# Selective-scan tower on one core: the step sizes' sum moved to TensorE, a fourth fed step in each unit, preparation products reordered

### What does this kernel compute?

```python
def mamba_block(x, inproj, convw, convb, xproj, dtw, dtb, Alog, Dp, outw):
    xi, z = jnp.split(x @ inproj.T, 2, axis=-1)
    ...  # causal convolution of xi over time
    xi = jax.nn.silu((xc + convb[None, :, None]).transpose(0, 2, 1))
    dbc = xi @ xproj.T
    delta = jax.nn.softplus(dbc[..., :DTR] @ dtw.T + dtb)
    Bm = dbc[..., DTR:DTR + N]
    Cm = dbc[..., DTR + N:]
    A = -jnp.exp(Alog)
    dA = jnp.exp(delta[..., None] * A)
    bx = (delta * xi)[..., None] * Bm[:, :, None, :]
    def step(h, t):
        da, b_, c = t
        h = da * h + b_
        return (h, jnp.einsum('bdn,bn->bd', h, c))
    ...
    y = ys.transpose(1, 0, 2) + Dp * xi
    return y * jax.nn.silu(z) @ outw.T
```

### What does the change do?

The sum softplus = relu + log part (`dl = dl + scr_c`) was one GpSimd operation in slot 7. Now TensorE adds the two as products with the identity into the two banks in slots 7 and 8, and ScalarE copies the result back in slots 8 and 9; the store of `dl` moves from slot 8 to slot 10. Every unit but the first now has four fed steps (3, 7, 11, 15), where three (3, 7, 11) were, and the first has two (11, 15) where it had one; the last unit had four already. The gate product moves from slot 8 to slot 2, in place of two products there whose result nobody read; its copy goes to a buffer that stands free (`z_raw`). The B products move from slots 6 and 7 to 9 and 10, the C products from 10 and 11 to 11 and 12. In slot 13 the low part's product is put ahead of the sum over states.

```diff
-PER_BLOCK = 29
+PER_BLOCK = 33
...
-FED, FED_LAST = (3, 7, 11), (3, 7, 11, 15)
+FED, FED_LAST = (3, 7, 11, 15), (3, 7, 11, 15)
...
-K_XI, K_DT, K_DP, K_OUT, K_B, K_Z, K_MS, K_C, K_LO = range(9)
+K_XI, K_DT, K_Z, K_DP, K_OUT, K_DL, K_B, K_MS, K_C, K_LO = range(10)
...
         def pool_share(eng, ops, unit, s):
             b, w = unit[1], unit_no(unit)
-            if s == 7:
-                eng.wait_ge(dt_log, w + 1)
-                eng.wait_ge(dl_stored, 16 * w)
-                ops.tensor_tensor(dl, dl, scr_c, ALU.add).then_inc(dt_made, 1)
             if s == 10:
-                eng.wait_ge(dt_made, w + 1)
+                eng.wait_ge(prep_read, prep_no(unit, K_DL, 1))
                 eng.wait_ge(uu_stored, 32 * w)
                 ops.tensor_tensor(uu, dl, xi[b], ALU.mult).then_inc(u_made, 1)
...
-                if s == 8:
-                    sp.wait_ge(dt_made, w + 1)
+                if s == 10:
+                    sp.wait_ge(prep_read, prep_no(unit, K_DL, 1))
                     sp.dma_start(dl_hbm[b], dl).then_inc(dl_stored, 16)
...
             def silu_of_gate(unit):
                 act.wait_ge(prep_read, prep_no(unit, K_Z, 1))
-                nc.scalar.activation(sz[unit[1]], sz[unit[1]], ACT.Silu).then_inc(z_ready, 1)
+                raw = sz[0] if isinstance(unit[0], int) and unit == (0, 0) else z_raw
+                nc.scalar.activation(sz[unit[1]], raw, ACT.Silu).then_inc(z_ready, 1)
...
+                if s == 2:
+                    if isinstance(i, int) and unit == (0, 1):
+                        act.wait_ge(stack_moved, 64)
+                    act.wait_ge(z_ready, w)
+                    for half, src in enumerate((low_bank, p_bank)):
+                        act.wait_ge(prep_mm, prep_no(unit, K_Z, half))
+                        nc.scalar.copy(z_raw[:, half * H:(half + 1) * H], src[:, :]).then_inc(prep_read, 1)
...
-                for kind, dst, half, src, at in ((K_B, brep[b], 0, low_bank, 7), (K_B, brep[b], 1, low_bank, 8),
-                                                 (K_C, crep[b], 0, p_bank, 11), (K_C, crep[b], 1, p_bank, 12)):
+                if s in (8, 9):
+                    half = s - 8
+                    act.wait_ge(prep_mm, prep_no(unit, K_DL, half))
+                    nc.scalar.copy(dl[:, half * H:(half + 1) * H], (low_bank, p_bank)[half][:, :]).then_inc(prep_read, 1)
+                for kind, dst, half, src, at in ((K_B, brep[b], 0, low_bank, 10), (K_B, brep[b], 1, p_bank, 11),
+                                                 (K_C, crep[b], 0, p_bank, 12), (K_C, crep[b], 1, p_bank, 13)):
...
-                if s == 9:
-                    for half, src in enumerate((low_bank, p_bank)):
-                        act.wait_ge(prep_mm, prep_no(unit, K_Z, half))
-                        nc.scalar.copy(sz[b][:, half * H:(half + 1) * H], src[:, :]).then_inc(prep_read, 1)
...
+                if s == 2:
+                    if b == 0:
+                        pe.wait_ge(wz_scaled, 2 * i + 2)
+                    for half, dst in enumerate((low_bank, p_bank)):
+                        gate_product(unit, half, dst, 1 if b and not half else 2)
...
-                if s == 2:
-                    pe.wait_ge(prep_read, prep_no(unit, K_XI, 1))
-                    for _ in range(2):
-                        nc.tensor.matmul(low_bank[:, :], ident, xi[b][:, 0:H], start=True, stop=True)
...
+                if s in (7, 8):
+                    half = s - 7
+                    n, dst = prep_no(unit, K_DL, half), (low_bank, p_bank)[half]
+                    pe.wait_ge(dt_log, w + 1)
+                    pe.wait_ge(prep_read, n - (1 if half == 0 and isinstance(i, int) and i == 0 else 2))
+                    nc.tensor.matmul(dst[:, :], ident, dl[:, half * H:(half + 1) * H], start=True, stop=False)
+                    nc.tensor.matmul(dst[:, :], ident, scr_c[:, half * H:(half + 1) * H], start=False, stop=True) \
+                        .then_inc(prep_mm, 1)
+                if s in (9, 10):
+                    half = s - 9
...
+                if s in (11, 12):
+                    half = s - 11
...
                     last.then_inc(prep_mm, 1)
+                    if s == 13:
+                        sum_states((i, 0) if b else (i - 1, 1), 2, 0)
...
-                if s >= 5 and s % 4 in (1, 2) and cur is not None:
+                if s >= 5 and s % 4 in (1, 2) and cur is not None and not (s == 13 and nxt is not None):
                     sum_states(cur, s // 4 - 1, s % 4 - 1)
```

More of the change, by code:

```diff
@@ L77 @@
 SECOND_AT, PREP_AT = {0: (0,), 1: (1,), 2: (2,), 3: (3,), 4: (4,), 5: (5,)}, {
-    5: (0,), 6: (1,), 7: (3, 4, 5), 8: (6, 7, 8)}
+    5: (0,), 6: (1, 2), 7: (3, 4), 8: (5, 6, 7, 8)}
 DIRECT = 4
-FED, FED_LAST = (3, 7, 11), (3, 7, 11, 15)
+FED, FED_LAST = (3, 7, 11, 15), (3, 7, 11, 15)
 DUMMIES = 6
 Q = H // 2
-K_XI, K_DT, K_DP, K_OUT, K_B, K_Z, K_MS, K_C, K_LO = range(9)
+K_XI, K_DT, K_Z, K_DP, K_OUT, K_DL, K_B, K_MS, K_C, K_LO = range(10)
 YZ = 0
@@ L114, in fed_no @@
 def fed_no(unit, s):
-    return 6 * unit[0] + (3 * unit[1] - 1 + FED_LAST.index(s))
+    return 8 * unit[0] + (4 * unit[1] - 1 + FED_LAST.index(s))
 def fed_turn(unit, s):
@@ L123, in fed_turn @@
         return 0, 4 * unit[0] + (2 * unit[1] + k // 2)
-    return 1, 2 * unit[0] + (unit[1] + k // 2)
+    return 1, 4 * unit[0] + (2 * unit[1] + k // 2)
 def driven_no(unit, s):
@@ L131, in driven_no @@
         return done
-    return 2 * (STEPS - 3) * unit[0] + ((STEPS - 3) * unit[1] + 2 + done)
+    return 2 * (STEPS - 4) * unit[0] + ((STEPS - 4) * unit[1] + 2 + done)
 def first_no(i, b):
-    return PER_BLOCK * i + (2 if b else -13)
+    return PER_BLOCK * i + (2 if b else -15)
 def prep_no(unit, kind, k=0):
@@ L151, in prep_no @@
     if kind == K_MS:
-        return first_no(i, b) - 4
+        return first_no(i, b) - 5
     if kind == K_OUT:
[L156 to L159, removed]
+        return first_no(i + 1, b) + 7 - b
+    at = {K_XI: k, K_DT: 2, K_Z: 3 - b + k, K_DP: 5 - b + k, K_DL: 8 - b + k, K_B: 10 - b + k, K_C: 13 - b + k,
+          K_LO: 15 - b + k}[kind]
+    if fixed and i == 0 and kind in (K_XI, K_Z, K_DP):
         at += 1
-    if fixed and unit == (BLOCKS - 1, 1) and (kind == K_LO or kind == K_C and k):
+    if fixed and unit == (BLOCKS - 1, 1) and kind in (K_C, K_LO):
         at -= 1
@@ L346, in tower_kernel @@
         c_gw = spare_lo
+        z_raw = hi[:, :].bitcast(F32)
         gate_stack = [t[:, 0:T] for t in stack]
@@ L1714, in prepare @@
                                 xi[b][:, half * H:(half + 1) * H], back=1 if half == 0 else 2)
-                if s == 2:
-                    pe.wait_ge(prep_read, prep_no(unit, K_XI, 1))
-                    for _ in range(2):
-                        nc.tensor.matmul(low_bank[:, :], ident, xi[b][:, 0:H], start=True, stop=True)
-                if s in (6, 7):
-                    half = s - 6
+                if s in (7, 8):
[8 more added lines that the diff above has]
+                    half = s - 9
                     if b == 0:
                         pe.wait_ge(wx_in, 16 * i + 16)
[L1723 to L1731, removed]
+                    product(prep_no(unit, K_B, half), (low_bank, p_bank)[half][:, :], wraw[:, XB:XB + P],
+                            xi[b][:, half * H:(half + 1) * H])
+                if s in (11, 12):
+                    half = s - 11
                     product(prep_no(unit, K_C, half), p_bank[:, :], wraw[:, XC:XC + P], xi[b][:, half * H:(half + 1) * H],
-                            1 if not half or b and is_last(unit) else 2)
+                            1 if half or b and is_last(unit) else 2)
                 if s in (13, 14):
```

### Where does the old version spend its time?

The page is one execution under the profiler, slowest core; times in us unless marked ns, Lnnn a source line. Parts: engine busy times, 40 slices in busy tenths (PEclk is TensorE's granted clock), DMA queues, the critical chain, the costliest instruction groups (busy, mean ns, idle before and its releaser), DMA issues.

```text
span 605.1 us, 6563 instructions
## 1 busy us (share of the span) xinstructions
PE 456.6 (75%) x1880; PEld 169.7 (28%) x1880; DVE 530.9 (88%) x517; ACT 348.9 (58%) x492; POOL 484.8 (80%) x231
## 2 busy tenths in 40 slices
PE   4578877776497769767776985787579645999995
PEld 2246322231122213222221322122134212233432
DVE  5646896999979999999999999999999999689684
ACT  1348896786748568766856675686875432222121
POOL 5432678889978999899799989979989958476882
PEclk9988996899979879987997999799899956899998
DMA  7611986788957897797779788768978979038001
GB/s 112 36 62 46 232 200 172 190 195 192 240 141 194 218 227 182 188 239 182 182 195 252 182 198 218 190 170 196 232 181 209 233 183 242 9 89 209 0 2 35
DMA packets 32453, 100.60 MB, mean 166 GB/s; under 512 B 6192, under 2 KB 8240, under 8 KB 32304
## 3 DMA queue, kind: packets, MB, share of 16 engines
q1 hardware_dynamic: 31920, 99.82, 65.7%
q0 software_dynamic: 512, 0.53, 2.5%
HBM read 92.99 MB, written 6.29 MB: 164 GB/s over the span
## 4 chain that ended last, share of the span: by engine, by line
DVE 31%; PE 23%; issue 22%; ACT 8%; DMA 8%; POOL 6%; DVEq 1%; SPq 1%; POOLq 0%; ACTq 0%
DVE u L1364 13%; PE u L1956 8%; DVE arena L1382 8%; DMA arena<-dl_hbm 6%; DVE arena L1378 5%; POOL arena L682 5%; PE y L1754 3%; PE low_bank L1740 2%; PE u L1781 1%; POOL arena L654 1%; ACT arena L1018 1%; DVE arena L1371 1%; DMA blk<-in_mpack 1%; DMA arena<-in_table,idx_u 1%; PE u L1578 1%
## 5 line engine op out<-in xcount | busy, mean ns | idle before, releaser
L682 POOL TENSOR_TENSOR arena<-arena 128x1024 f32<-128x1024 f32 x128 | 301.4, 2366 | 42.5 <-DVE arena L1382 31.2
L1382 DVE TENSOR_TENSOR_SCAN arena<-arena,u 128x1024 f32<-128x1024 f32 x105 | 240.1, 2287 | 12.9 <-ACT arena L1018 1.6
L1018 ACT ACTIVATE arena<-arena,a_cur 128x1024 f32<-128x1024 f32 x103 | 117.2, 1145 | 42.4 <-DMA arena<-dl_hbm 41.1
L1781 PE MATMUL u<-stack,sel 128*128 128x512 f32 x202 | 81.6, 488 | 79.5 <-DVE arena L1382 64.8
L1364 DVE TENSOR_TENSOR u<-u,arena 128x1024 f32<-128x1024 f32 x105 | 127.1, 1210 | 13.7 <-PE u L1781 11.3
L1754 PE MATMUL y<-arena,cst 128*32 128x512 f32 x512 | 79.3, 720 | 16.6 <-POOL arena L682 16.6
L1781 PEld LDWEIGHTS u<-stack,sel 128*128 128x128 f32 x202 | 33.1, 202 | 149.5 <-DVE arena L1382 100.5
L1956 PE MATMUL u<-arena 128*64 128x512 f32 x256 | 59.1, 605 | 1.0 <-DVE arena L1504 1.0
L687 POOL TENSOR_TENSOR arena<-arena 128x1024 f32<-128x1024 f32 x23 | 54.4, 2367 | 0.0
L1378 DVE TENSOR_TENSOR_SCAN arena<-u,arena 128x1024 f32<-128x1024 f32 x23 | 52.2, 2270 | 0.0
L1018 ACT ACTIVATE u<-arena,a_cur 128x1024 f32<-128x1024 f32 x23 | 25.7, 1119 | 38.2 <-DVE arena L1382 36.2
(11 more groups left out here) (391 smaller groups left out, 738.2 us busy)
## 6 DMA issues: line engine op xcount, KB each, us to landing
arena<-dl_hbm SPq DMA_DIRECT2D x126, 512.0 KB, 4.7
arena<-uu_hbm SPq DMA_DIRECT2D x23, 512.0 KB, 6.2
arena<-x_hbm SPq DMA_DIRECT2D x16, 512.0 KB, 11.7
dl_hbm<-arena SPq DMA_DIRECT2D x8, 512.0 KB, 5.4
wraw<-in_wpack SPq DMA_DIRECT2D x4, 385.5 KB
uu_hbm<-arena SPq DMA_DIRECT2D x16, 64.0 KB, 3.8
arena<-in_lattice SPq DMA_DIRECT2D x1, 1024.0 KB, 10.1
arena<-in_spack SPq DMA_DIRECT2D x1, 768.0 KB, 4.2
```

The lines of the kernel that those rows point to most:

```text
L682: nc.gpsimd.tensor_tensor(hst[t % H_RING], hst[t % H_RING], crep[unit[1]], ALU.mult).then_inc(hc_done, 1)
L1018: nc.scalar.activation(decay, dta[t % A_RING], ACT.Exp, scale=a_cur[:, g:g + 1]).then_inc(dta_ready, 1)
L1382: nc.vector.tensor_tensor_scan(hst[s % H_RING], dta[s % A_RING], u_pair[s % 2][:, :], 0.0, ALU.mult, ALU.add).then_inc(scan_done, 1)
L1781: last = nc.tensor.matmul(u_pair[t % 2][:, half * H:(half + 1) * H], sel[:, SEL + g * P:SEL + (g + 1) * P], stack[b][:, o:o + H], start=Tr ...
```

### How fast was the old version?

| | before |
|---|---|
| time, median of 3 (lowest, highest) | 608.01 us (607.03, 609.33) |
| profiled execution: its time, its span | 606.94 us, 605.1 us |
| VectorE busy | 530.9 us, 88% |
| GpSimd busy | 484.8 us, 80% |
| TensorE matmul busy | 456.6 us, 75% |
| ScalarE busy | 348.9 us, 58% |
| one stretch of 53 us in the middle (280 to 333 us): VectorE, GpSimd, TensorE, ScalarE busy | 50.76, 48.88, 39.03, 37.48 us |
| the same stretch: DMA share, granted TensorE clock | 0.82, 0.92 |

### What was predicted before the run?

The prediction took VectorE to bound the units: 608.0 - 14.9 = 593.1 us from the step 15 saving and the vanished waits, then about 5 us given back in waits for GpSimd, so 598 us, range 591.5 to 606 us.

### Faster or slower?

Change in run time: -1.5%.

The changed kernel takes 598.22 us, median of 4 runs (596.35 to 600.73), against 607.52 us (606.84 to 609.33) for the kernel before in the same runs: a ratio of 0.985, with 0.983 to 0.988 as the 95% interval. The profiled execution has a span of 595.8 us, where before it was 605.1 us.

What follows compares the result with a forecast made beforehand.

Steps and rivals of the forecast that it cites:

- VectorE bounds the units, and step 15 as a fed step saves 1.36 us in seven of them, 9.5 us.: Step 15 on VectorE: 3.54 us driven, against 2.18 us for fed step 11; 1.36 us removed in seven units, 9.5 us.
- The wait of 0.90 us ahead of step 15 goes, up to 5.4 us in six units.: VectorE's wait for TensorE's spread ahead of step 15: most of 0.90 us should go in six units, up to 5.4 us.
- GpSimd keeps its work while the unit shrinks and gives back about 5 us, 0.5 to 1 us per unit.: GpSimd's unit of 50.6 us against VectorE's 52.1 us: waits of some 0.5 to 1 us per unit, about 5 us back.
- TensorE's four identity products are off the path.: On TensorE, four identity products replace two idle ones and one spread, off the path; no time counted.
- The DMA share of 0.82 mostly holds.: One more spread load per unit meets a DMA share of 0.82, which should mostly hold; no time counted.

### Why was the prediction right?

The prediction was 598 us and 598.22 us was measured. The main cause of the gain is a pair. In seven units step 15 became a scan alone, so VectorE, which bounds the units, lost one multiply in each, 7 x 1.31 = 9.2 us (a driven step takes 3.51 us, a lone scan 2.20 us). And GpSimd gave up the sum of the step sizes, 2.36 us, and so had room for the fed product; without that the multiplies bring almost nothing. The number that shows it: with the fourth fed step alone, and the sum left on GpSimd, the kernel took 606.1 us against 607.3 us for the kernel before in the same runs; with the same kernel, but one other GpSimd multiply of a unit cut from 1024 to 64 columns, it took 597.1 us (607.9 us for the kernel before in its runs). With the sum moved and no fourth fed step it took 604.9 us.

Step by step:

- *VectorE bounds the units, and step 15 as a fed step saves 1.36 us in seven of them, 9.5 us.* Right; measured 1.31 us each, 9.2 us.
- *The wait of 0.90 us ahead of step 15 goes, up to 5.4 us in six units.* Right in kind, and in size partly by luck: there were five such waits, of 0.74 to 1.79 us, 5.5 us in all, and they went. With the new ones that came, VectorE's waits in the five units from the first to the sixth multiply with the gate (one per unit) fell from 6.4 to 2.8 us. But this was not the order in slot 13: with the sums put ahead of the low part again the changed kernel took 597.1 us. With the sum moved but step 15 still driven the wait was gone as well, and a unit took 53.35 instead of 54.40 us. There GpSimd was earlier and the order was new; which of the two did it was not taken apart. The cause that the prediction gave, a sum over states and a low part queued ahead of the spread, is half of it. TensorE's rows at that place, in the kernel before (sum, then the larger piece of the low part) and in the changed kernel (the low part's two pieces, then the sum):

```profile
276.29 1.93 PE L1754 MATMUL y<-arena,cst 128*32 128x512 f32 x8 [1.35 <-POOL arena L682]
...
278.16 1.98 PE L1740 MATMUL low_bank<-arena,cst 128*64 128x512 f32 x4
```

```profile
268.56 1.08 PE L1749 MATMUL low_bank<-arena,cst 128*64 128x512 f32 x4
269.57 0.73 PE L1754 MATMUL low_bank<-stack,minus 64*128 64x512 f32 x2
270.22 1.07 PE L1765 MATMUL y<-arena,cst 128*32 128x512 f32 x8
```

  In the kernel before TensorE had stood idle for 2.73 us, run one spread and waited 1.35 us for GpSimd; then sum and low part ran at a granted clock of 0.50, the lower level (1.2 GHz), and these two rows took 3.9 us. In the changed kernel the same products ran at 1.00 (2.4 GHz) and took 2.15 us. It was so in all five units before, and the two waits for the spread that were left in the changed kernel's five units (0.34 and 0.74 us) also stood behind products at the lower clock. The wait of 0.90 us was the lateness of GpSimd and the slower clock together; how much each had of it is not shown.
- *GpSimd keeps its work while the unit shrinks and gives back about 5 us, 0.5 to 1 us per unit.* The mechanism was right and the term too large: the waits for the fed product were 0.31 to 0.41 us in five units, 1.75 us in all. With one GpSimd multiply of each unit cut from 1024 to 64 columns the changed kernel took 594.6 us, and its five middle units 3.0 us less; that is the most that GpSimd is shown to cost them. The count of 50.6 us for its unit had left out two scalings of weights, 0.72 us each, in every second unit; measured were 51.1 us. By busy time it had become the second limit, 198.9 of 206 us beside VectorE's 198.5 us.
- *TensorE's four identity products are off the path.* This is the step that failed. In the first unit VectorE's wait at step 10 grew by 1.5 us; other waits there shrank, and 0.4 us of it is left in the time. Before and after:

```profile
100.52 1.23 DVE L1364 TENSOR_TENSOR u<-u,arena 128x1024 f32<-128x1024 f32 x1 [4.21 <-PE u L1781]
```

```profile
101.08 1.23 DVE L1369 TENSOR_TENSOR u<-u,arena 128x1024 f32<-128x1024 f32 x1 [5.75 <-PE u L1792]
```

  The four new products took 5.4 us there (95.19 to 100.58 us), the slowest of them 1.91 us where the last took 1.02 us. TensorE's timeline of the changed kernel:

```profile
88.33 1.12 PE L1682 MATMUL p_bank<-arena,w_dt 128*128 128x512 f32 x2 [1.54 <-ACT hi L963]
...
95.19 1.43 PE L1730 MATMUL low_bank<-arena,cst 128*128 128x512 f32 x2 [4.41 <-ACT arena L976]
...
96.41 1.91 PE L1731 MATMUL low_bank<-arena,cst 128*128 128x512 f32 x2
...
98.12 1.61 PE L1730 MATMUL p_bank<-arena,cst 128*128 128x512 f32 x2
...
99.56 1.02 PE L1731 MATMUL p_bank<-arena,cst 128*128 128x512 f32 x2
...
100.02 1.02 PE L1792 MATMUL u<-stack,sel 128*128 128x512 f32 x2
```

  The spread for step 10 (L1792) stands behind them, and behind ScalarE's logarithm (L976) that they wait for. That logarithm itself ended at 95.1 us, where it had ended at 93.0 us: the gate product now comes first, and the product of the step sizes (L1682) waited 1.54 us for ScalarE to copy the gate product. So the new places of the products may have a part in it beside the four; no run took them apart. In the kernel before, the gate and B products had stood ahead of the same spread. In the seventh unit another wait for a spread grew from 0.27 to 0.78 us; the spread there stood behind a product for C that had waited for ScalarE's copy, not behind the four.
- *The DMA share of 0.82 mostly holds.* It rose to 0.92 over 206 us, and the loads of the step sizes landed in 5.3 us instead of 4.7 us (medians of the page); in the five middle units no wait of VectorE for the decays they feed was seen.
- *Not in the sum at all:* the last unit took 3.1 us longer in the profiled execution. VectorE waited 2.99 us there for the closing norm, which TensorE fed late at a clock of 0.71 over 8 us:

```profile
460.59 0.75 DVE L1395 SCALAR_TENSOR_TENSOR arena<-p_bank,coef,x2g 128x512 f32<-128x512 f32 x1 [2.99 <-ACT arena L1062]
```

So the mechanism held, but the closeness of the total is in part luck, as the errors cancel: the waits for GpSimd cost 3.2 us less than forecast and 1 us more of old waits went, against 3.1 us lost in the last unit, 1.1 us of new waits for spreads, and 0.4 and 0.5 us in the first and the seventh unit.

### What carries over to other kernels?

When work moves from the bounding engine to another, count the second engine's work for one period of the loop, small operations included, and hold it against the new period: here the same shift brought 1.2 us with GpSimd busy for 52.9 of a unit's 54.3 us, and 9 to 11 us with 2.2 to 2.4 us of GpSimd's work taken away. The wait will not always name the culprit: the spreads that VectorE waited for came from TensorE, and were late because TensorE had waited for GpSimd and then ran at its lower clock. A step that no longer needs a product also makes the order of the products around it indifferent.

### What did the runs show of the hardware?

VectorE's multiply of 128 x 1024 floats took 1.21 us and GpSimd's 2.37 us, a ratio of 1.96. The Trainium skill gives the same ratio, 1.96, for an addition of 2048 elements (GPSIMD Engine Reference, section 3.1, Elementwise — side-by-side cycle accounting); this case's traces agree at 1024. Moving it cost GpSimd 2.36 us and saved VectorE 1.31 us, and paid only while GpSimd had the time.

TensorE's granted clock was not the same from kernel to kernel in the 8 us ahead of the closing norm, where TensorE was busy without a pause. Just ahead of that stretch it had worked through small products with pauses of 0.49 and 0.77 us, in both kernels; in the changed one the clock fell there. Changed kernel and kernel before, the same products (start, duration, instruction):

```profile
452.76 3.62 PE L1808 MATMUL y<-arena,d_mat 128*128 128x512 f32 x4
```

```profile
463.62 1.88 PE L1797 MATMUL y<-arena,d_mat 128*128 128x512 f32 x4
```

The four took 3.62 us at the lower level (1.2 GHz) and 1.88 us at the higher (2.4 GHz). Over the eight profiled executions the stretch from the seventh to the eighth gate multiply follows that clock: 58.9 us three times and 59.3 us at 1.00, 60.4 at 0.83, 60.9 at 0.84 and at 0.79, 62.0 at 0.71. The Trainium skill lays the clock to a gate that lets through K of N pulses, depending on how busy the array has been (TensorE: Matmul & The Clock Gate, section What's actually happening). The two levels are in this trace; no run here shows why the clock fell in one kernel and not in the other. Both executions of the kernel before had 1.00, and so had both kernels with a GpSimd multiply cut short. Whether the change's timing brings the lower clock about or executions differ by chance stays open. Between 1.00 and 0.71 the stretch differs by 3.1 us.
